# Expert weights of a three-layer kernel loaded from two DMA queues in place of one

## The chip, the cores and the metric

The kernel runs on one core of a Trainium2 chip. The core has five engines with instruction streams of their own: TensorE (PE, matrix products), VectorE (DVE), ScalarE (ACT), GpSimd (POOL) and SyncE (SP), which here does nothing but start DMA transfers. Engines wait for each other by semaphores. SP and ACT can each start transfers, on a DMA queue of their own; 16 DMA engines move the data. On-chip memory (SBUF) has 128 partitions. The metric is the device time of one execution in microseconds, the median of several runs.

## The reference

A block of three layers on `x` (2 x 128 tokens, width 1024), in float32: cross-attention over a context, a state-space mixer, and a mixture of experts. The change touches the last one alone:

```python
def _L0_ffn_ref(x, gate_w, w1, w2, shared_w1, shared_w2):
    # H, I, E, TOP_K = 1024, 704, 16, 6;  shared width 1408
    xf = x.reshape(-1, Hd)                                   # 256 tokens
    shared_out = _silu_and_mul(xf @ shared_w1.T) @ shared_w2.T
    probs = softmax(xf @ gate_w.T)
    routing_weights, selected = top_k(probs, TOP_K)
    combine = zeros((T, E)).at[arange(T)[:, None], selected].add(routing_weights)
    gate_up = einsum('th,teo->teo', xf, w1)                  # all 16 experts for all tokens
    ...
    moe_out = einsum('te,tei,ehi->th', combine, act, w2)
    return moe_out + shared_out
```

(`w1` is 16 x 1408 x 1024, `w2` is 16 x 1024 x 704.) All experts are computed for all tokens, and each weight is used once, so the stage reads all of its weights from HBM.

## The kernel before

The program is a chain of blocks: layer norm, attention, layer norm, mixer, layer norm, router, experts. Within a block each engine's program is written out by hand in Python; the order on an engine is the order in the text, and nothing reorders it. Float32 products are made of three float32r products each (high x high, low x high, high x low), so every weight tile is split into a high part (ScalarE) and a low part (VectorE or GpSimd).

**The expert stage** (`ffn_block`) takes the 16 experts two at a time: 8 pairs (`PAIRS`), and then the shared expert, of the same size as a pair. Each of these 9 parts has 1408 hidden columns in 11 blocks of 128 (`JB`), which makes 99 steps. A step needs a gate tile, an up tile (both from `w1`, "rows") and a down tile (from `w2`, "cols"). The weights have to be transposed on the way, which VectorE does in 32 x 32 blocks; for that the 128 partitions of a weight buffer are loaded as four groups of 32 (`Q`), quarter `a` on the partitions 32a to 32a+31, each by a transfer of its own:

- `ffn_load_rows` (L1319) starts four transfers of 256 KB into the slot `s` of `f.nat`: 32 partitions, 8 pieces of 1 KB in each. `f.nat` has three slots; step j uses slot j mod 3.
- `ffn_load_cols` (L1324) starts four transfers into a third of `f.nat_c`: 32 partitions, 32 pieces of 512 bytes in each (512 KB), or of 384 bytes (384 KB) for the last third. One such group serves four steps (the last one three).

**Who starts them.** SP alone (L1369 to L1387). At step j of a part it waits until VectorE has transposed both halves of the rows of step j (`turned`, L1373), then starts the rows of step j+2, and at j = 0, 4 and 8 also the next group of columns. At j = 9 and 10 the rows are those of the next part. The first loads of the stage (rows of steps 0 and 1, columns of the first four) are started by SP in the router block (L1197 to L1199).

**What a step does.** VectorE: transposes the rows when they have landed (`turn_rows`, L1469: half w = 0 for the gate, w = 1 for the up tile) and the columns (`turn_cols`, L1479) into `f.wt`, subtracts for the low parts (L1484), multiplies the up product by the weighted silu (f_a, L1495), and subtracts for the low part of that (f_a_lo, L1499). ScalarE: copies `f.wt` to the high parts (`hi`, L1426, three a step), makes the high part of f_a (f_a_hi, L1439) and the silu (L1431). GpSimd: the low part of the up tile (L1397) and the silu times the routing weight (L1409). TensorE: the up product of step j, the gate product of step j+1, then the accumulation of step j into four banks (L1537 to L1542), which needs f_a_lo and the low part of the down tile.

ScalarE's order in a step, around the place of the change (L1437 to L1444):

```python
hi(step + 1, 1, slot(j + 1))                 # high part of the up tile of the next step
act.wait_ge(act_ready, step + 2)             # f_a of this step is there
act.activation(f.a_hi[:, :], f.a[:, :], ACT.Copy).then_inc(act_hi, 1)
hi(step + 1, 2, slot(j + 1))                 # high part of the down tile
silu(step + 1)
hi(step + 2, 0, slot(j + 2))                 # high part of the gate tile after that
```

Of the kernel before, what the change touches and what calls it, by code (L numbers as in the profile page):

```python
# [21 lines left out]
P = 128  # L22
# [14 lines left out]
JB = PAIR // P  # L37
PAIRS = EXPERTS // 2
Q = 32
QW = PAIR // 4  # L40
# [823 lines left out]
def mixer_block(nc, sem, in_proj, out_proj, t, m):  # L864
# [21 lines left out]
    W = 2  # L886
    CREDIT = 4

    with nc.Block() as block:
        @block.sync  # L890
        def _(sp):
# [14 lines left out]

            sp.wait_ge(turned, CREDIT + 1)
            load_rows(2, 0, 0)
# [392 lines left out]
def expert_rows(w1, q, j):  # L1301


    def src(a):
        return w1.rearrange("e (s o) h -> o (e s) h", s=4)[
            j * Q:(j + 1) * Q, bass.ds(q * 8, 8), a * 2 * P:(a + 1) * 2 * P]
    return src


def expert_cols(w2, q):  # L1310

    def src(a, col, n):
# [6 lines left out]
def ffn_load_rows(sp, f, s, src):  # L1319
    for a in range(4):  # L1320
        sp.dma_start(f.nat[a * Q:(a + 1) * Q, s, :, :], src(a)).then_inc(f.rows_loaded[s], 16)  # L1321


def ffn_load_cols(sp, f, c, src):  # L1324

    n = min(4, JB - 4 * c) * Q
    for a in range(4):
        sp.dma_start(f.nat_c[a * Q:(a + 1) * Q, c, :, 0:n], src(a, 4 * c * Q, n)).then_inc(f.cols_loaded[c], 16)  # L1328


def ffn_block(nc, sem, w1, w2, sw1, sw2, out, t, f, comb):
# [12 lines left out]
    cw_ready = sem("ffn_cw")  # L1344
    SHARED = PAIRS
    CREDIT = 6
    slot = ffn_slot

    def uses(s):
# [2 lines left out]
    def rows_landed(q, j):  # L1352

        q, j = q + j // JB, j % JB
        return q * (64 * uses(slot(j))) + 64 * (j // 3 + 1)

    with nc.Block() as block:
        @block.sync
        def _(sp):
            def shared_rows(j):  # L1360

                def src(a):
                    return sw1.rearrange("(s o) h -> o s h", s=8)[j * Q:(j + 1) * Q, :, a * 2 * P:(a + 1) * 2 * P]
                return src

            def shared_cols(a, col, n):
                return sw2.rearrange("(b p) i -> p b i", p=Q)[:, :, a * QW + col:a * QW + col + n]

            def pair(q, next_rows, next_cols):  # L1369
                for j in range(JB):  # L1370


                    sp.wait_ge(turned, 3 * (q * JB + j) + (2 + CREDIT))  # L1373
                    if j + 2 < JB:
                        ffn_load_rows(sp, f, slot(j + 2), shared_rows(j + 2) if q is SHARED else expert_rows(w1, q, j + 2))
                    elif next_rows is not None:
                        ffn_load_rows(sp, f, slot(j + 2), next_rows(j + 2 - JB))
                    cols = shared_cols if q is SHARED else expert_cols(w2, q)
                    if j in (0, 4):
                        ffn_load_cols(sp, f, 1 + j // 4, cols)  # L1380
                    elif j == 8 and next_cols is not None:
                        ffn_load_cols(sp, f, 0, next_cols)

            with sp.Fori(0, PAIRS - 1) as q:
                pair(q, lambda j: expert_rows(w1, q + 1, j), expert_cols(w2, q + 1))
            pair(PAIRS - 1, shared_rows, shared_cols)
            pair(SHARED, None, None)  # L1387
# [31 lines left out]
        @block.scalar  # L1419
        def _(act):  # L1420
            def hi(step, w, s):

                act.wait_ge(turned, 3 * step + (w + 1 + CREDIT))
                act.activation(f.w_hi[:, s, w, :], f.wt[:, w, :], ACT.Copy).then_inc(w_hi_done, 1)  # L1426

            def silu(step):
                act.wait_ge(gate_filled, step + 1)
                act.wait_ge(sgc_ready, step + 1)  # L1430
                act.activation(f.sg[:, :], GBK[:, 0:TOK], ACT.Silu).then_inc(silu_done, 1)  # L1431

            def pair(q, last=False):
                for j in range(JB):
                    step, left = q * JB + j, JB - 1 - j if last else JB
                    if left:
                        hi(step + 1, 1, slot(j + 1))  # L1437
                    act.wait_ge(act_ready, step + 2)
                    act.activation(f.a_hi[:, :], f.a[:, :], ACT.Copy).then_inc(act_hi, 1)  # L1439
                    if left:  # L1440
                        hi(step + 1, 2, slot(j + 1))
                        silu(step + 1)
                    if left > 1:
                        hi(step + 2, 0, slot(j + 2))  # L1444
            act.sem_inc(silu_done, 1)
            act.sem_inc(sgc_ready, 1)
            for w in range(3):
                hi(0, w, 0)
            silu(0)
            hi(1, 0, 1)  # L1450
            with act.Fori(0, PAIRS) as q:
                pair(q)
            pair(SHARED, last=True)

        @block.vector
# [319 lines left out]
```

## Time and profile before

| | |
|---|---|
| median of 3 runs | 2328.29 us (2328.27 to 2331.62) |
| the profiled execution: its span, first to last instruction | 2329.2 us |
| mean granted clock of TensorE | 0.966 of full speed |
| TensorE busy | 2080.0 us (89%) |
| VectorE / ScalarE / GpSimd busy | 1563.4 / 951.3 / 770.7 us |
| DMA: all from SP's queue | 260.62 MB, 55.4% of the 16 engines' time |
| of that for the experts: rows and columns | 352 + 44 transfers of 256 KB, 72 of 512 KB, 36 of 384 KB |
| the expert stage | from about 1394 us to the end |

The profile is of one execution. Busy shares are means over stages with different limits; what bounds the expert stage is seen in windows of that stage, in the waits within it, and in the distance from step to step. A wait is put down to the operation that released it. DMA share is the time that packets took over that of 16 engines; since packets overlap a little it can exceed 1.

### The profile page before, as it was taken

The page shows a single profiled execution, that of the slowest core. Times are in us where ns is not written, and L with a number is a line of the kernel's source. Part 1 is how long each engine was busy: PE and PEld are TensorE (multiplying, and loading weights), DVE is VectorE, ACT ScalarE, POOL GpSimd, SP SyncE. Part 2 cuts the span into 40 slices and gives each one's busy share as a digit, 9 for nine tenths or more (in the row PEclk, how much of TensorE's full clock was granted, in tenths as well). Part 3 has the DMA queues.
Part 4 walks back from the last instruction along what each step waited for, and adds up shares of the span by engine and source line. Part 5 has one row for each costly group of instructions (what it writes and reads, how often), then busy time and mean ns, then how long its engine had stood idle before and what let it go on. Part 6 is the DMA issues. An engine that isn't in the chain of part 4 may idle for free. (4 is left out here: it accounts for less than half of the span.)

```text
span 2329.2 us, 38212 instructions
## 1 busy us (share of the span) xinstructions
PE 2080.0 (89%) x13302; PEld 1848.1 (79%) x13302; DVE 1563.4 (67%) x2506; ACT 951.3 (41%) x1355; POOL 770.7 (33%) x501
## 2 busy tenths in 40 slices
PE   5999999699999972799999969999989899998988
PEld 4888888588888861688787848888889888888987
DVE  4345444535454451799999958887888888787886
ACT  3445444334444440343443324444434444443443
POOL 1123112112231210466666613333333333333332
PEclk9999999899999985899999979999999999999999
DMA  4111211211112112445545349999899999989994
GB/s 139 38 63 45 72 45 59 100 55 45 63 53 64 36 42 38 117 117 127 128 115 135 91 80 177 162 162 180 157 169 175 171 164 172 174 156 170 172 167 90
DMA packets 351532, 261.19 MB, mean 112 GB/s; under 512 B 68800, under 2 KB 342208, under 8 KB 351488
## 3 DMA queue, kind: packets, MB, share of 16 engines
q1 hardware_dynamic: 351488, 260.62, 55.4%
q8 instruction: 26, 0.43, 0.1%
q14 instruction: 18, 0.15, 0.0%
HBM read 259.51 MB, written 1.05 MB: 112 GB/s over the span
## 5 line engine op out<-in xcount | busy, mean ns | idle before, releaser
L1426 ACT ACTIVATE f_w_hi<-f_wt 128x1024 fp32r<-128x1024 f32 x297 | 315.2, 1061 | 465.5 <-DVE f_wt L1469 404.0
L70 PE MATMUL bank<-t_xn_hi,f_w_hi 128*128 128x256 f32 x1584 | 445.8, 281 | 19.9 <-DVE f_w_lo L1484 19.9
L71 PE MATMUL bank<-t_xn_lo,f_w_hi 128*128 128x256 f32 x1584 | 443.4, 280 | 0.0
L72 PE MATMUL bank<-t_xn_hi,f_w_lo 128*128 128x256 f32 x1584 | 443.3, 280 | 0.0
L1397 POOL TENSOR_TENSOR f_w_lo<-f_wt,f_w_hi 128x1024 fp32r<-128x1024 f32 x99 | 237.7, 2401 | 538.5 <-ACT f_w_hi L1426 538.5
L70 PEld LDWEIGHTS bank<-t_xn_hi,f_w_hi 128*128 128x128 f32 x1584 | 299.6, 189 | 28.1 <-DVE f_w_lo L1484 23.9
L71 PEld LDWEIGHTS bank<-t_xn_lo,f_w_hi 128*128 128x128 f32 x1584 | 299.8, 189 | 3.9
L1469 DVE STREAM_TRANSPOSE f_wt<-f_nat 128x512 f32<-128x512 f32 x396 | 256.3, 684 | 66.3 <-DMA f_nat<-in_L_ffn_w 50.0
L72 PEld LDWEIGHTS bank<-t_xn_hi,f_w_lo 128*128 128x128 f32 x1584 | 299.5, 189 | 0.0
L238 POOL TENSOR_TENSOR a_w_lo<-a_w_nat,a_w_hi 128x2048 fp32r<-128x2048 f32 x32 | 147.6, 4613 | 379.7 <-ACT a_w_hi L289 373.2
L1484 DVE TENSOR_TENSOR f_w_lo<-f_wt,f_w_hi 128x1024 fp32r<-128x1024 f32 x198 | 241.9, 1237 | 4.0 <-ACT f_w_hi L1426 3.0
L70 PE MATMUL bank<-a_ctx_hi,a_kv_hi 128*128 128x512 f32 x512 | 204.8, 400 | 10.1 <-issue 8.2
L70 PE MATMUL bank<-f_w_hi,f_a_hi 128*128 128x512 f32 x396 | 165.8, 419 | 42.9 <-DVE f_a_lo L1499 38.6
L72 PE MATMUL bank<-a_ctx_hi,a_kv_lo 128*128 128x512 f32 x512 | 201.1, 393 | 0.0
L71 PE MATMUL bank<-a_ctx_lo,a_kv_hi 128*128 128x512 f32 x512 | 200.9, 392 | 0.0
L72 PE MATMUL bank<-f_w_hi,f_a_lo 128*128 128x512 f32 x396 | 158.8, 401 | 0.0
L71 PE MATMUL bank<-f_w_lo,f_a_hi 128*128 128x512 f32 x396 | 158.3, 400 | 0.0
L70 PE MATMUL bank<-t_xn_hi,m_w_hi 128*128 128x256 f32 (+1 forms) x536 | 155.8, 291 | 1.9 <-DVE m_w_lo L1024 1.9
L71 PE MATMUL bank<-t_xn_lo,m_w_hi 128*128 128x256 f32 (+1 forms) x536 | 152.5, 285 | 0.0
L72 PE MATMUL bank<-t_xn_hi,m_w_lo 128*128 128x256 f32 (+1 forms) x536 | 152.4, 284 | 0.0
L394 DVE TENSOR_TENSOR a_v_lo<-bank,a_v_hi 128x512 fp32r<-128x512 f32 x64 | 44.3, 692 | 138.4 <-ACT a_v_hi L308 138.4
L1499 DVE TENSOR_TENSOR f_a_lo<-f_a,f_a_hi 128x256 fp32r<-128x256 f32 x99 | 134.0, 1354 | 0.5 <-ACT f_a_hi L1439 0.5
(239 smaller groups left out, 4691.8 us busy)
## 6 DMA issues: line engine op xcount, KB each, us to landing
f_nat<-in_L_ffn_w SPq DMA_DIRECT2D x352, 256.0 KB, 5.8
m_nat<-in_L_attn_in_proj_w SPq DMA_DIRECT2D x256, 128.0 KB, 4.4
f_nat_c<-in_L_ffn_w SPq DMA_DIRECT2D x64, 512.0 KB, 11.7
a_w_nat<-in_L_xattn_Wq SPq DMA_DIRECT2D x16, 1024.0 KB, 5.2
a_w_nat<-in_L_xattn_Wo SPq DMA_DIRECT2D x16, 1024.0 KB, 4.9
m_nat_c<-in_L_attn_out_proj_w SPq DMA_DIRECT2D x32, 512.0 KB, 5.4
f_nat_c<-in_L_ffn_w SPq DMA_DIRECT2D x32, 384.0 KB, 8.6
f_nat<-in_L_ffn_shared_w SPq DMA_DIRECT2D x44, 256.0 KB, 6.8
```

Source lines behind the costliest of these rows:

```text
L70: pe.matmul(out, sh, mh, start=first and i == 0, stop=False)
L71: pe.matmul(out, sh, ml, start=False, stop=False)
L72: mm = pe.matmul(out, sl, mh, start=False, stop=last and i == n - 1)
L238: pool.tensor_tensor(lo, nat, hi.bitcast(F32), ALU.subtract).then_inc(sem_done, 1)
L394: dve.tensor_tensor(a.v_lo[at], R[:, :].rearrange("p (r d) -> p r d", r=4), a.v_hi[at].bitcast(F32), ALU.subtract).then_inc(vt_lo, 1)
L1397: pool.tensor_tensor(f.w_lo[:, s, 1, :], f.wt[:, 1, :], f.w_hi[:, s, 1, :].bitcast(F32), ALU.subtract).then_inc(lo_pool, 1)
L1426: act.activation(f.w_hi[:, s, w, :], f.wt[:, w, :], ACT.Copy).then_inc(w_hi_done, 1)
L1469: ins = dve.transpose(f.wt[:, w, :].rearrange("p (k b o) -> p b k o", k=KD, b=4)[:, 2 * e:2 * e + 2], f.nat[:, slot(j), at:at + 2, :].rear ...
L1484: dve.tensor_tensor(f.w_lo[:, s, w, :], f.wt[:, w, :], f.w_hi[:, s, w, :].bitcast(F32), ALU.subtract).then_inc(lo_dve, 1)
L1499: dve.tensor_tensor(f.a_lo[:, :], f.a[:, :], f.a_hi[:, :].bitcast(F32), ALU.subtract).then_inc(act_lo, 1)
```

## The change

The rows and columns of the expert stage are loaded from two queues. The two load functions take an engine and a list of quarters. A new function `load_after(eng, quads, q, j)` holds what SP did at step j. SP calls it, behind the same wait as before, for the quarters 0 and 1 (partitions 0 to 63); ACT calls it for the quarters 2 and 3 (partitions 64 to 127), behind the `hi` of the up tile of step j, which itself waits for the same count of `turned`. The semaphores of the landing still count four transfers. ACT's loop over the parts is one shorter and its last expert pair is written out behind it, since the next part's weights come from another tensor there. The first loads, in the router block, stay all on SP.

```diff
+    SP_QUADS, ACT_QUADS = (0, 1), (2, 3)
...
+    def load_after(eng, quads, q, j):
...
+        if j + 2 < JB:
+            ffn_load_rows(eng, f, slot(j + 2), rows(j + 2), quads)
+        elif next_rows is not None:
+            ffn_load_rows(eng, f, slot(j + 2), next_rows(j + 2 - JB), quads)
+        if j in (0, 4):
+            ffn_load_cols(eng, f, 1 + j // 4, cols, quads)
+        elif j == 8 and next_cols is not None:
+            ffn_load_cols(eng, f, 0, next_cols, quads)
...
                     sp.wait_ge(turned, 3 * (q * JB + j) + (2 + CREDIT))
-                    if j + 2 < JB:
...
+                    load_after(sp, SP_QUADS, q, j)
...
                         hi(step + 1, 1, slot(j + 1))
+                        if j + 1 < JB:
+                            load_after(act, ACT_QUADS, q, j + 1)
+                        else:
+                            load_after(act, ACT_QUADS, SHARED if isinstance(q, int) else q + 1, 0)
                     act.wait_ge(act_ready, step + 2)
...
             for w in range(3):
                 hi(0, w, 0)
+                if w == 1:
+                    load_after(act, ACT_QUADS, 0, 0)
             silu(0)
             hi(1, 0, 1)
-            with act.Fori(0, PAIRS) as q:
+            with act.Fori(0, PAIRS - 1) as q:
                 pair(q)
+            pair(PAIRS - 1)
             pair(SHARED, last=True)
```

What this makes of the instruction streams is seen best in the parts that are written out, where no register instructions stand between. SP before, from the end of the loop into the last expert pair (f_nat are the rows, f_nat_c the columns; a row with "x4" is four such instructions):

```order
L1384 COMPARE_AND_BRANCH
L1321 DMA f_nat<-in_L_ffn_w 32x8x256 x4
L1328 DMA f_nat_c<-in_L_ffn_w 32x32x128 x4
L1321 DMA f_nat<-in_L_ffn_w 32x8x256 x16
L1328 DMA f_nat_c<-in_L_ffn_w 32x32x96 x4
```

SP after, the same place:

```order
L1395 COMPARE_AND_BRANCH
L1321 DMA f_nat<-in_L_ffn_w 32x8x256 x2
L1328 DMA f_nat_c<-in_L_ffn_w 32x32x128 x2
L1321 DMA f_nat<-in_L_ffn_w 32x8x256 x8
L1328 DMA f_nat_c<-in_L_ffn_w 32x32x96 x2
```

Every group has half its transfers left on SP, in the same order.

ACT before, from the end of the loop into the shared part (f_w_hi is `hi`, f_sg the silu):

```order
L1426 ACTIVATE f_w_hi<-f_wt 128x1024
L1439 ACTIVATE f_a_hi<-f_a 128x256
L1426 ACTIVATE f_w_hi<-f_wt 128x1024
L1431 ACTIVATE f_sg<-bank 128x256
L1426 ACTIVATE f_w_hi<-f_wt 128x1024 x2
```

ACT after, a step with columns in the last expert pair (the second f_w_hi of the first row is that of the up tile):

```order
L1437 ACTIVATE f_w_hi<-f_wt 128x1024 x2
L1321 DMA f_nat<-in_L_ffn_w 32x8x256 x2
L1328 DMA f_nat_c<-in_L_ffn_w 32x32x96 x2
L1454 ACTIVATE f_a_hi<-f_a 128x256
L1437 ACTIVATE f_w_hi<-f_wt 128x1024
L1442 ACTIVATE f_sg<-bank 128x256
```

The two, or in a step with columns four, transfers stand between the high part of the up tile and f_a_hi.

## Rows read from the trace of the kernel before

**Rows 1.** Page, part 2: busy tenths and GB/s in 40 slices of 58 us.

```profile
PE   5999999699999972799999969999989899998988
DMA  4111211211112112445545349999899999989994
GB/s 139 38 63 45 72 45 59 100 55 45 63 53 64 36 42 38 117 117 127 128 115 135 91 80 177 162 162 180 157 169 175 171 164 172 174 156 170 172 167 90
```

**Rows 2.** Waits, expert stage: who waits <- for whom: us in total, times, longest.

```profile
DVE f_wt L1469 <- DMA f_nat<-in_L_ffn_w: 50.0, 16, 4.9
...
DVE f_wt L1469 <- DMA f_nat<-in_L_ffn_shared_w: 6.9, 3, 3.1
```

**Rows 3.** Timeline, VectorE: start us, length us, line, operation, [idle before <- releaser].

```profile
1404.66 0.38 DVE L1495 TENSOR_TENSOR f_a<-bank,f_sgc 128x256 f32<-128x256 f32 x1
...
1723.39 0.42 DVE L1495 TENSOR_TENSOR f_a<-bank,f_sgc 128x256 f32<-128x256 f32 x1 [1.19 <-PE bank L72]
...
1729.50 1.30 DVE L1469 STREAM_TRANSPOSE f_wt<-f_nat 128x512 f32<-128x512 f32 x2 [3.44 <-DMA f_nat<-in_L_ffn_w]
...
1734.30 0.39 DVE L1495 TENSOR_TENSOR f_a<-bank,f_sgc 128x256 f32<-128x256 f32 x1
...
1744.16 0.42 DVE L1495 TENSOR_TENSOR f_a<-bank,f_sgc 128x256 f32<-128x256 f32 x1 [1.17 <-PE bank L72]
...
1752.81 0.42 DVE L1495 TENSOR_TENSOR f_a<-bank,f_sgc 128x256 f32<-128x256 f32 x1 [1.17 <-PE bank L72]
...
2318.93 0.42 DVE L1495 TENSOR_TENSOR f_a<-bank,f_sgc 128x256 f32<-128x256 f32 x1 [4.76 <-PE bank L72]
```

**Rows 4.** Windows: us; PE, PEld, DVE, ACT, POOL busy; granted clock, DMA share, GB/s.

```profile
1633.50:1645.00 11.50, 9.77 (x58) 8.89 (x59) 8.70 (x11) 3.87 (x6) 4.58 (x3) 0.85 0.73 143
...
1747.00:1773.00 26.00, 25.78 (x181) 23.80 (x181) 22.47 (x28) 12.00 (x16) 9.45 (x6) 1.00 1.06 178
```

**Rows 5.** Windows: Wq in attention (727), then the stage's first columns.

```profile
727.00:728.50 1.50, 1.50 (x8) 1.16 (x7) 0.30 (x1) 0.00 (x0) 0.00 (x0) 1.00 1.04 359
...
1374.50:1375.00 0.50, 0.47 (x5) 0.15 (x2) 0.00 (x0) 0.00 (x0) 0.00 (x0) 1.00 1.21 209
1375.50:1379.50 4.00, 0.27 (x2) 0.17 (x2) 2.66 (x10) 0.69 (x4) 0.00 (x0) 1.00 1.22 176
1380.50:1381.00 0.50, 0.05 (x1) 0.00 (x0) 0.47 (x2) 0.00 (x0) 0.00 (x0) 0.50 1.18 210
1386.50:1387.00 0.50, 0.50 (x3) 0.41 (x2) 0.00 (x0) 0.00 (x0) 0.00 (x0) 0.50 1.15 236
```

**Rows 6.** Timeline of SP's queue (length is the issue's); then all column issues, min/median/max.

```profile
1705.25 1.83 SPq L1321 DMA_DIRECT2D f_nat<-in_L_ffn_w  x4
1707.29 7.90 SPq L1328 DMA_DIRECT2D f_nat_c<-in_L_ffn_w  x4
...
1707.29 0.96 SPq L1328 DMA_DIRECT2D f_nat_c<-in_L_ffn_w  x2
...
1715.49 2.59 SPq L1321 DMA_DIRECT2D f_nat<-in_L_ffn_w  x1
...
1745.14 6.78 SPq L1328 DMA_DIRECT2D f_nat_c<-in_L_ffn_w  x4
...
L1328 SPq DMA_DIRECT2D f_nat_c<-in_L_ffn_w x92: 316/1185/4640, 1397.3 to 2159.3; - x92
```

**Rows 7.** Timeline, a plain step: ScalarE, VectorE, TensorE around f_a_lo.

```profile
1760.32 1.06 ACT L1426 ACTIVATE f_w_hi<-f_wt 128x1024 fp32r<-128x1024 f32 x1 [2.51 <-DVE f_wt L1469]
...
1761.92 0.42 ACT L1439 ACTIVATE f_a_hi<-f_a 128x256 fp32r<-128x256 f32 x1 [0.54 <-DVE f_a L1495]
...
1762.96 1.20 DVE L1499 TENSOR_TENSOR f_a_lo<-f_a,f_a_hi 128x256 fp32r<-128x256 f32 x1
...
1763.94 0.28 PE L72 MATMUL bank<-t_xn_hi,f_w_lo 128*128 128x256 f32 x1
...
1764.30 0.47 PE L70 MATMUL bank<-f_w_hi,f_a_hi 128*128 128x512 f32 x1
```

More of the change, by code:

```diff
@@ L1316, in expert_cols, with ffn_load_rows, ffn_load_cols @@
     return src
[L1319 to L1324, printed above, removed]
+def ffn_load_rows(eng, f, s, src, quads=range(4)):
+    for a in quads:
+        eng.dma_start(f.nat[a * Q:(a + 1) * Q, s, :, :], src(a)).then_inc(f.rows_loaded[s], 16)
+def ffn_load_cols(eng, f, c, src, quads=range(4)):
     n = min(4, JB - 4 * c) * Q
-    for a in range(4):
-        sp.dma_start(f.nat_c[a * Q:(a + 1) * Q, c, :, 0:n], src(a, 4 * c * Q, n)).then_inc(f.cols_loaded[c], 16)
+    for a in quads:
+        eng.dma_start(f.nat_c[a * Q:(a + 1) * Q, c, :, 0:n], src(a, 4 * c * Q, n)).then_inc(f.cols_loaded[c], 16)
 def ffn_block(nc, sem, w1, w2, sw1, sw2, out, t, f, comb):
@@ L1355, in rows_landed, with shared_rows, src, shared_cols @@
         return q * (64 * uses(slot(j))) + 64 * (j // 3 + 1)
+    def shared_rows(j):
+        def src(a):
+            return sw1.rearrange("(s o) h -> o s h", s=8)[j * Q:(j + 1) * Q, :, a * 2 * P:(a + 1) * 2 * P]
+        return src
+    def shared_cols(a, col, n):
+        return sw2.rearrange("(b p) i -> p b i", p=Q)[:, :, a * QW + col:a * QW + col + n]
+    def load_after(eng, quads, q, j):
+        if q is SHARED:
+            rows, cols, next_rows, next_cols = shared_rows, shared_cols, None, None
+        else:
+            rows, cols = (lambda n: expert_rows(w1, q, n)), expert_cols(w2, q)
+            if isinstance(q, int) and q == PAIRS - 1:
+                next_rows, next_cols = shared_rows, shared_cols
+            else:
+                next_rows, next_cols = (lambda n: expert_rows(w1, q + 1, n)), expert_cols(w2, q + 1)
+        if j + 2 < JB:
[6 more added lines that the diff above has]
+            ffn_load_cols(eng, f, 0, next_cols, quads)
     with nc.Block() as block:
@@ L1359, in _, with pair @@
         def _(sp):
[L1360 to L1369, printed above, removed]
+            def pair(q):
                 for j in range(JB):
                     sp.wait_ge(turned, 3 * (q * JB + j) + (2 + CREDIT))
-                    if j + 2 < JB:
[L1375 to L1382, printed above, removed]
+                    load_after(sp, SP_QUADS, q, j)
             with sp.Fori(0, PAIRS - 1) as q:
-                pair(q, lambda j: expert_rows(w1, q + 1, j), expert_cols(w2, q + 1))
-            pair(PAIRS - 1, shared_rows, shared_cols)
-            pair(SHARED, None, None)
+                pair(q)
+            pair(PAIRS - 1)
+            pair(SHARED)
             for b in range(BATCH):
@@ L1437, in pair @@
                         hi(step + 1, 1, slot(j + 1))
+                        if j + 1 < JB:
+                            load_after(act, ACT_QUADS, q, j + 1)
+                        else:
+                            load_after(act, ACT_QUADS, SHARED if isinstance(q, int) else q + 1, 0)
                     act.wait_ge(act_ready, step + 2)
@@ L1448, in _ @@
                 hi(0, w, 0)
+                if w == 1:
+                    load_after(act, ACT_QUADS, 0, 0)
             silu(0)
             hi(1, 0, 1)
-            with act.Fori(0, PAIRS) as q:
+            with act.Fori(0, PAIRS - 1) as q:
                 pair(q)
+            pair(PAIRS - 1)
             pair(SHARED, last=True)
```

## The prediction, made before the changed kernel ran

> **What bounds the kernel now.** I read the slices first. TensorE is at 9 tenths in most slices, but only from the 25th slice on (the expert stage, from about 1394 us) are the DMA engines at 9 too, moving 156 to 180 GB/s [rows 1]. So that stage has two candidates, and its 99 steps must be looked at one by one.
>
> The first operation of every step that needs the "up" product is VectorE's f_a. Its starts give the step time [rows 3]: 1752.81 less 1744.16 is 8.65 us, and three such steps in a row keep TensorE busy for 25.78 of 26 us at a granted clock of 1.00 [rows 4]. A plain step is therefore TensorE's. From the first f_a (1404.66) to the last (2318.93) are 914.3 us for 98 steps; at 8.65 they would take 847.7. **66.6 us are lost**, and the question is to whom.
>
> The waits say so: VectorE's transposes wait for the weights' DMA 50.0 + 6.9 = 56.9 us, in 19 waits [rows 2]. One of them stands in [rows 3]: the transpose at 1729.50 waited 3.44 us; the two steps around it took 10.91 and 9.86 us, 3.5 us more than two plain ones. The other 9.7 us come behind such waits: the step after some stalls runs at a granted clock of 0.85 (between the two levels, 1.2 and 2.4 GHz, so part of the stretch at the lower), after an idle TensorE [rows 4].
>
> Why are the weights late? Each step asks for 1.05 MB of rows; three steps in eleven ask for a column group too, of 2.10 MB (or 1.57). SP's queue shows it [rows 6]: four rows at 1705.25, four columns at 1707.29, the next step's rows from 1715.49. These 4.19 MB had landed at 1729.50, 24.25 us after the first issue: 173 GB/s. They were wanted at 1726.06 (1729.50 less the wait), after 20.8 us. **A rate up by 17%, to 201 GB/s, would remove the stall.** The group of 1.57 MB (issued at 1745.14 [rows 6]) makes no stall: TensorE is not idle behind it [rows 4].
>
> Is 173 GB/s the engines' limit? Wq, also 1 KB pieces but over all 128 partitions in one transfer, moves 359 GB/s [rows 5]. The rows and columns go as four transfers of 32 partitions each, one behind the other in one queue. A column quarter of 0.52 MB takes 3 us at 176 GB/s, and the rate jumps to 209 to 236 for half a microsecond at 1374.5, 1380.5 and 1386.5, 6 us apart, so once in two quarters [rows 5]: it jumps where the stream passes from partitions 0-63 to 64-127 or back, and not between the two quarters of one half (one window over such a place, 1375.5 to 1379.5, has 176). I read this as each half of the partitions having a path of its own, of some 180 GB/s, of which the single queue fills one at a time.
>
> The Trainium skill ("SBUF — State Buffer", Door 1: The DMA port swizzle) gives a cause: partitions 0 to 31 reach the same eight DMA ports as 0 to 63, and 64 to 127 the other eight. The jumps above agree.
>
> **The change, part by part.**
>
> 1. *Two queues.* Quarters 0 and 1 stay on SP, 2 and 3 go to ACT; bytes, sizes and trigger (the count `turned`) stay. Both queues then have work for different halves at the same time. Bounds of the rate: below, no change (173); above, the 128-partition row (359). I take well over the 201 needed, nearer the upper row, since the jumps at the half switch show that the other half accepts data while the first drains. Then all DMA stalls go: -56.9 us. With TensorE no longer idle, most of the 9.7 us of slower clock go as well. I keep 3 us for the first steps, which follow the router's idle TensorE: the loads of the first step stay on SP, unchanged. Sum: -63.6. What is late next: TensorE itself, 8.65 us a step.
>
> 2. *Removed from SP.* Half its issues. SP waits only for `turned`, nobody waits for SP but through the DMAs, so this alone is worth nothing.
>
> 3. *Added to ACT.* Two row issues in each of 97 steps, two column issues more in 26 of them (three in an expert pair, two in the shared part), each with a register instruction or so, between f_w_hi of the "up" weights and f_a_hi. On SP four row issues with a free queue took 1.83 us, 0.5 us each [rows 6]; no row of before has them on ACT. Place in a plain step [rows 7]: f_w_hi starts 1760.32, f_a_hi 1761.92, and f_a_hi (0.42 us) is not needed before VectorE starts f_a_lo at 1762.96. The issues may thus take until 1762.54, 2.22 us after f_w_hi's start. This cover matters: TensorE's last gate matmul starts at 1763.94, the accumulation only at 1764.30, just behind f_a_lo's end (1762.96 + 1.20 = 1764.16) [rows 7], so beyond 2.22 us every delay is TensorE's. Behind the issues on ACT stand f_a_hi, f_w_hi of the columns and the silu, for which VectorE, GpSimd and TensorE wait. Two issues are 1.0 us: hidden. Four are 2.0: hidden by 0.2, if ACT's sequencer issues while f_w_hi runs. If it waits for f_w_hi to end (1.06 us), two still fit, and four are 0.85 us over, 26 times: 22 us. Lower bound 0; nothing here can gain. I take 0.2 us each, 5 us, nearer to SP's row than to the other end.
>
> 4. *The last expert pair is unrolled on ACT.* SP had that already with loops and none of its rows shows a gap for it; I cost it at nothing.
>
> **The sum.** The profiled execution's span is 2329.2 us: 2329.2 - 63.6 + 5 = 2270.6. The span is 0.9 above the median of the runs (2328.29), so I give **2270 us**, 2.5% faster. The forecast's own range: all 66.6 gone and ACT free, 2262; ACT at 22 us, 2287; with a stall or two left, 2290.
>
> **The rivals.**
>
> *The halves still take turns.* One queue already keeps the 16 DMA engines busy, to a share of 1.2 [rows 5]. If they serve two queues in turn and in step with each other, both halves are never written at once, and the rate is as now: 2328. For it: nothing in the trace has two queues at work. Against it: the jumps. The chance is 0.12.
>
> The skill speaks for this rival: "DMA: Bandwidth & Descriptors" (Issuing engines are not separate DMA queues; Rules for kernel authors) holds that issuing from several engines only saves issue time and that two halves serialize, and "SBUF — State Buffer" (Can I just issue two DMAs to hit both halves?) gives 6% more for two over one. No run here shows two queues. By 6% the 24.25 us would become 22.9, the stall 2.1 in place of 3.44, and the time about 2302, an estimate from that page.
>
> *A partial overlap.* The rate rises by half of what is needed, 8%: 24.25 becomes 22.45 us, a stall of 1.65 in place of 3.44, so about half of the 66.6 stays: 2300. Same rows; chance 0.10.
>
> *ACT is held in the issue (slower).* With a full queue an issue does not return: the four columns at 1707.29 took 7.90 us, the next row issue 2.59 [rows 6], and the median column issue of the stage is 1.19. SP could stand that, ACT can't. With columns at SP's 1.98 us each, a column step has 1.0 + 3.95 = 4.95 us of issues, 2.7 beyond the cover of 2.22; 26 times that is 71 us. If the stalls go all the same, 2336; if the rate stays too, which is when the queue is full, up to 2399. It outweighs the gain of 63.6 from 2.4 us beyond the cover, that is from about 1.8 us for a column issue. For it: SP's rows. Against it: each queue now holds half as much (two rows and two columns), and on SP the first two columns behind four rows went through in 0.96 us before the queue held it [rows 6]. Chance 0.16, with slower issues on ACT than on SP for other reasons included.
>
> **How the numbers follow.** Forecast 0.62 (2262 to 2290), partial 0.10 (2290 to 2323), turns 0.12 (within 5 us of 2328), held 0.16 (2333 and up). A measurement of this kernel can tell about 0.2%, 5 us, from no change. Faster: 0.62 + 0.10 = 0.72; same 0.12; slower 0.16. The range reaches from 2258 (a little below the forecast's bound, for plain steps a shade under 8.65) to 2332: 0.62 + 0.10 + 0.12 = 0.84.
>
> **What would show it.** Right: stage windows with 250 GB/s or more while both queues work, no DMA wait of VectorE over 1 us after the first pair, f_a 8.65 us apart in all eleven steps, the time of four rows and four columns to landing about halved. Wrong in step 1: the rate after a column group still 175 to 190, waits of 3 us. Wrong in step 3: f_a_hi starting more than 2.22 us behind f_w_hi, DMA issues of over 1 us in ACT's rows, TensorE idle before the accumulation, f_a more than 8.65 apart in the three column steps of a pair and not in the others. Wrong in the sum: no stall, but plain steps longer than 8.65 us, or a granted clock under 1.00 where TensorE has no idle time.

## The result, and the profile after

The changed kernel takes **2271.13 us** (median of 4 runs, 2268.20 to 2271.36) against 2329.95 us for the kernel before, run beside it: a ratio of 0.9739, 95% interval 0.9723 to 0.9754. The forecast was 2270 us. The profiled execution has a span of 2269.5 us (its time is 2271.22) at a mean granted clock of 0.961 (before 2329.2 and 0.966).

The page of the changed kernel: the 40 slices (now of 57 us), two queues with their packets, MB and share of the 16 engines' span, and the chain that ended last, by engine.

```profile
PE   4999999789999994399999986999999999999998
DMA  4111121222111102445555517577776877768782
GB/s 134 47 58 53 52 68 37 79 75 74 46 48 63 50 34 26 103 112 128 122 124 125 124 52 150 158 185 194 177 189 159 196 188 181 180 162 203 176 194 76
...
q1 hardware_dynamic: 244640, 184.84, 32.5%
q10 hardware_dynamic: 106848, 75.78, 13.6%
...
PE 37%; DVE 1%; issue 1%; ACTq 0%; ACT 0%; DVEq 0%
```

Against [rows 1]: in the expert stage, from the 25th slice on, the DMA engines stand mostly at 7 tenths (5 to 8) where they stood at 9, and move 150 to 203 GB/s where it was 156 to 180. They do the same work sooner and then pause. ACT's queue (q10) carries 75.78 MB. The chain that ended last, as far as the profile follows it (39% of the span), is almost TensorE alone.

The waits of the expert stage after (in all, times, longest), from the third line of the list on:

```profile
DVE f_a L1513 <- PE bank L72: 119.5, 98, 4.7
...
DVE f_wt L1487 <- DVEq L1524: 9.4, 1, 9.4
PE bank L70 <- DVE f_a_lo L1517: 4.7, 5, 2.0
ACT f_a_hi L1454 <- issue: 4.2, 2, 2.4
```

The two lines of [rows 2], 56.9 us in 19 waits of VectorE for a DMA, have no counterpart: no line of the list names a DMA. VectorE now waits in every step for TensorE (98 times, f_a).

VectorE's timeline after: the first f_a of the stage, four in the middle, and the last.

```profile
1408.97 0.39 DVE L1513 TENSOR_TENSOR f_a<-bank,f_sgc 128x256 f32<-128x256 f32 x1
...
1705.39 0.42 DVE L1513 TENSOR_TENSOR f_a<-bank,f_sgc 128x256 f32<-128x256 f32 x1 [1.21 <-PE bank L72]
...
1714.01 0.42 DVE L1513 TENSOR_TENSOR f_a<-bank,f_sgc 128x256 f32<-128x256 f32 x1 [1.18 <-PE bank L72]
...
1722.68 0.42 DVE L1513 TENSOR_TENSOR f_a<-bank,f_sgc 128x256 f32<-128x256 f32 x1 [1.20 <-PE bank L72]
1731.33 0.42 DVE L1513 TENSOR_TENSOR f_a<-bank,f_sgc 128x256 f32<-128x256 f32 x1 [1.21 <-PE bank L72]
...
2259.28 0.42 DVE L1513 TENSOR_TENSOR f_a<-bank,f_sgc 128x256 f32<-128x256 f32 x1 [4.68 <-PE bank L72]
```

The column group that stalled in [rows 3] is the first of a pair, 2.10 MB. In the middle of the stage after the change it is issued at 1688.0. The steps that stand where [rows 3] had 10.91 and 9.86 us, the third and fourth from that issue on, take 8.62 and 8.67 us (from 1705.39), and the step behind the next group (1.57 MB, issued at 1722.6) takes 8.65. From the first f_a to the last are 850.3 us for 98 steps, against 914.3 before: **64.0 us less**, and 2.6 above 98 times 8.65.

Ahead of the first f_a the profiled execution lost 4.3 us (1408.97 instead of 1404.66), and that is not all spread between executions. Three stretches separate the four kernels with all transfers on SP (before, and experiments 2 to 4 below) from the eight with issues on ScalarE (after, and the others), without an overlap:

- from VectorE's L1063 to L1095, in the mixer: 394.8 to 394.9 us against 395.4 to 395.7 (after: 0.85 more than before);
- from L1095 to L1241, in the router: 20.55 to 20.65 us against 22.01 to 22.31 (1.38 more). TensorE's small products there run at a granted clock of 0.50 from 1369.5 to 1372.7 before, and from 1372.7 to 1377.5 after;
- from the first transpose of the stage to the first f_a: 12.48 to 12.53 us against 12.92 and more (0.40 more). ScalarE's first issues stand here.

So 2.6 of the 4.3 us come with the change, most of it in blocks whose code the diff doesn't touch. Whether it is the issues on ScalarE or the longer program with its unrolled pair, no run separates, and why the clock stays low for longer is open. The other 1.7 us I take as spread between executions. The sum closes: 2329.2 - 64.0 + 4.3 = 2269.5.

Windows after: one in which both queues carry columns; one in which ACT's is empty; two behind the issue of the 2.10 MB group; and the stretch of time that had a clock of 0.85 in [rows 4].

```profile
1728.50:1732.00 3.50, 3.50 (x32) 3.50 (x32) 2.29 (x5) 1.27 (x2) 0.70 (x1) 1.00 1.17 323
1704.00:1705.00 1.00, 1.00 (x11) 1.00 (x10) 0.18 (x1) 0.78 (x1) 0.00 (x0) 1.00 1.08 177
...
1688.00:1696.00 8.00, 7.94 (x56) 7.25 (x56) 7.53 (x9) 3.37 (x5) 3.70 (x3) 1.00 1.05 208
1696.00:1702.00 6.00, 5.89 (x41) 5.28 (x40) 5.32 (x7) 3.56 (x5) 3.16 (x2) 1.00 1.16 291
...
1633.50:1645.00 11.50, 11.46 (x87) 10.80 (x86) 9.12 (x13) 5.05 (x6) 3.40 (x3) 1.00 0.84 193
```

The queues in the first of these windows, 3.5 us long:

```profile
DMA packets 2992, 1.13 MB, mean 323 GB/s; under 512 B 2992, under 2 KB 2992, under 8 KB 2992
## 3 DMA queue, kind: packets, MB, share of 16 engines
q10 hardware_dynamic: 1617, 0.61, 63.6%
q1 hardware_dynamic: 1375, 0.52, 53.8%
```

Two queues on different halves of the partitions move 323 GB/s here, 174 and 149 each, where the single queue had 176 [rows 5]; with ACT's queue empty SP's has 177 as before. The share of the engines is the same 1.1 to 1.2 in both, so that share says nothing of the rate. With rows and columns mixed the rate is lower: 208 for 8 us behind the issue of the 2.10 MB group, then 291. TensorE is busy in all these windows, at a granted clock of 1.00.

A column step (1.57 MB) on ScalarE, GpSimd and VectorE after (ACTq are ScalarE's DMA issues), one timeline for each engine:

```profile
1721.51 1.06 ACT L1437 ACTIVATE f_w_hi<-f_wt 128x1024 fp32r<-128x1024 f32 x1 [2.51 <-DVE f_wt L1487]
1721.65 0.89 ACTq L1321 DMA_DIRECT2D f_nat<-in_L_ffn_w  x2
1722.72 1.06 ACTq L1328 DMA_DIRECT2D f_nat_c<-in_L_ffn_w  x2
1723.89 0.42 ACT L1454 ACTIVATE f_a_hi<-f_a 128x256 fp32r<-128x256 f32 x1 [1.32 <-DVE f_a L1513]
...
1722.65 2.41 POOL L1408 TENSOR_TENSOR f_w_lo<-f_wt,f_w_hi 128x1024 fp32r<-128x1024 f32 x1 [4.64 <-ACT f_w_hi L1437]
...
1724.35 0.99 DVE L1517 TENSOR_TENSOR f_a_lo<-f_a,f_a_hi 128x256 fp32r<-128x256 f32 x1
```

The first issue starts at 1721.65, while f_w_hi runs (1721.51 to 1722.57), and the fourth ends at 1723.78. f_a_hi starts 2.38 us after f_w_hi, 0.16 past the 2.22 that the prediction allowed, and still the next f_a comes 8.65 us after this one. Experiments 9 and 10 say why.

### The profile page after: what moved, and what is told of

It reads as the page before. It is cut to its first block and busy times, and to the rows that moved or that the text cites. A ratio compares the mean times of both kernels' runs of the same rounds, so it can differ in the third digit from the quotient of the medians.

```text
span 2269.5 us, 38168 instructions
## 1 busy us (share of the span) xinstructions
PE 2067.8 (91%) x13302; PEld 1839.7 (81%) x13302; DVE 1543.9 (68%) x2506; ACT 954.8 (42%) x1355; POOL 765.8 (34%) x501
## 3 DMA queue, kind: packets, MB, share of 16 engines
q10 hardware_dynamic: 106848, 75.78, 13.6%
## 5 line engine op out<-in xcount | busy, mean ns | idle before, releaser
L70 PE MATMUL bank<-f_w_hi,f_a_hi 128*128 128x512 f32 x396 | 162.8, 411 | 10.4 <-DVE f_a_lo L1517 4.7
L382 DVE TENSOR_TENSOR a_k_lo<-bank,a_k_hi 128x512 fp32r<-128x512 f32 x64 | 44.3, 692 | 133.0 <-ACT a_k_hi L294 133.0
## 6 DMA issues: line engine op xcount, KB each, us to landing
f_nat_c<-in_L_ffn_w SPq DMA_DIRECT2D x34, 512.0 KB, 11.8
```

Source lines behind the costliest of these rows:

```text
L70: pe.matmul(out, sh, mh, start=first and i == 0, stop=False)
L382: dve.tensor_tensor(a.k_lo[:, at], J[ch % 2][:, :], a.k_hi[:, at].bitcast(F32), ALU.subtract).then_inc(k_lo, 1)
```

## The experiments

The theory: a stream of 32-partition transfers is limited by the half of the partitions that it writes, to some 180 GB/s; what helps is that both halves are written at once, and ScalarE's issues are hidden as long as they return quickly. The rivals: it is the second queue as such; the order of the quarters as such; or something that the issues on ScalarE or SP do.

**1. Two queues on the same half.** SP takes the quarters 0 and 2, ScalarE 1 and 3, so that first both write partitions 0 to 63, then both 64 to 127.

```diff
-    SP_QUADS, ACT_QUADS = (0, 1), (2, 3)
+    SP_QUADS, ACT_QUADS = (0, 2), (1, 3)
```

> The changed kernel with the quarters dealt out otherwise: SP has quarters 0 and 2, ACT 1 and 3. The two queues are as many and as full as before, but at the same moment both write the same half of the partitions (0 and 1, then 2 and 3). Theory (each half has a path of its own, of about 180 GB/s): while both queues work the rate is near 190 and not 290 GB/s, VectorE waits for the rows again, about 3 us twice in an expert pair, and the time is 2310 to 2335 us. Rival 1 (two queues are faster as such, whatever they write): 290 GB/s, no wait, 2271. Rival 2 (the gain is SP's issue time, halved): 2271 too.

Measured: 2294.62 us, ratio 0.9859 (0.9843 to 0.9875). Windows of a column group:

```profile
1736.00:1738.50 2.50, 2.50 (x23) 2.50 (x23) 1.33 (x4) 1.06 (x1) 0.03 (x1) 1.00 1.30 186
1738.50:1740.00 1.50, 1.50 (x15) 1.50 (x14) 1.50 (x3) 0.42 (x1) 1.50 (x1) 1.00 1.21 295
1740.50:1742.00 1.50, 1.43 (x10) 1.16 (x9) 1.50 (x3) 1.02 (x2) 0.65 (x2) 1.00 1.30 184
```

Two queues, each with 0.23 MB in the first window, and 186 GB/s together: no more than one queue alone. In the second window they move 295, which I read as one queue being a quarter ahead, so that the halves differ. The stalls come back in part: VectorE waits 16.3 + 3.2 us for the weights. So it isn't the second queue as such. The theory's rate held; its time (2310 and more) was too high, by that reading because a queue that runs ahead makes the halves differ for a part of each group.

**2. One queue, quarters in the order 0, 2, 1, 3.** The kernel before with another order in both load functions, so that the half changes after each quarter.

```diff
-    for a in range(4):
+    for a in (0, 2, 1, 3):
```

> The kernel before, all on SP, with the order of the four quarters 0, 2, 1, 3 in place of 0, 1, 2, 3. The stream passes from one half of the partitions to the other at each transfer, twice as often as before. Theory: the jumps to 210 to 236 GB/s come twice as often, the mean rate of a column group rises from 173 to 185 or so, the wait of 3.4 us shrinks to about 2, the time is 2295 to 2315. Rival 1 (two queues as such) and rival 2 (issue time): nothing changes, 2328.

Measured: 2313.46 us, ratio 0.9937 (0.9920 to 0.9953); VectorE waits 34.4 + 6.0 us for the weights in place of 56.9. It is inside the theory's range, near its upper end.

**3. One queue, cut finer.** The kernel before, each transfer cut in two, in the order of quarters 0, 2, 0, 2, 1, 3, 1, 3; the counts of the landing semaphores doubled.

```diff
+ORDER = [(a, h) for pair in ((0, 2), (1, 3)) for h in range(2) for a in pair]
...
-    for a in range(4):
+    for a, h in ORDER:
```

> The kernel before, all on SP, each transfer cut in two (128 KB of rows, 256 KB of columns) and the halves of the partitions alternating at each (quarters 0, 2, 0, 2, 1, 3, 1, 3). The stream changes the half four times as often as before, and SP has twice the issues. Theory: at this grain the transfer behind can start on its half while the one ahead still drains, the rate is 200 to 290 GB/s, most waits go, and the time is 2268 to 2300 with one queue only. Rival 1 (it takes two queues): the rate stays at 175 to 190, 2320 to 2330. Rival 2 (SP's issue time is what held the loads back): twice the issues, slower than 2328.

Measured: 2277.04 us, ratio 0.9781 (0.9765 to 0.9798). A window of the middle of the stage:

```profile
1701.00:1707.50 6.50, 6.42 (x47) 5.90 (x46) 4.86 (x7) 3.31 (x5) 3.15 (x2) 1.00 1.13 253
```

One queue moves 253 GB/s here, the waits of 56.9 us are down to 11.8 + 1.6, and nine tenths of the gain are there with SP alone. The second queue is one way to have both halves written, not the cause.

**4. No columns.** The kernel before without the loads of the column groups after the first (the first group's weights are used in all steps).

```diff
-                    if j in (0, 4):
-                        ffn_load_cols(sp, f, 1 + j // 4, cols)
...
-                c, jj = j % JB // 4, j % JB % 4
+                c, jj = 0, j % JB % 4
```

> The kernel before, all on SP, in which the first column group is loaded once and used in all steps; the column weights of the others are not loaded (that part of the computation is left out). Rows as before. It shows the time without the DMA stalls and without any issue on ACT. Theory (after the change the stage is TensorE's alone, at 8.65 us a step, and the issues on ACT cost nothing): 2265 to 2272, the same as the changed kernel within 0.2%. Rival (the changed kernel still pays for the issues on ACT, the 5 us of the prediction or more, or for DMA): 2262 or less, 0.3% and more below the changed kernel.

Measured: 2265.18 us, ratio 0.9732 (0.9716 to 0.9748). The first f_a is at 1402.82, the last at 2252.01: 849.2 us for the 98 steps, with a third of the stage's traffic gone and no issue on ScalarE. The changed kernel has 850.3. So the columns' loads and ScalarE's issues together cost it about 1.1 us in these steps; the rest is TensorE's pace in this order of the work. The medians are further apart, 2265.18 and 2271.13 us, 0.26%, between what the theory and the rival wanted. The difference lies ahead of the first f_a: 6.2 us in the two profiled executions, of which 2.7 are the three stretches named above that every kernel with issues on ScalarE has longer.

**5. Twice the issues on ScalarE.** The kernel after, each of ScalarE's transfers cut in two; bytes and places are the same.

```diff
     for a in quads:
-        eng.dma_start(f.nat[a * Q:(a + 1) * Q, s, :, :], src(a)).then_inc(f.rows_loaded[s], 16)
+        for k in (slice(0, 4), slice(4, 8)) if a >= 2 else (slice(0, 8),):
+            eng.dma_start(f.nat[a * Q:(a + 1) * Q, s, k, :], src(a)[:, k, :]).then_inc(f.rows_loaded[s], 16)
```

> The kernel after, with each of ScalarE's transfers cut in two (half the pieces each, same bytes, same places): four row issues in a step in place of two, eight issues in a column step in place of four. It measures the cover of 2.22 us that the prediction gave ScalarE's issues. Theory (the cover exists and ends): in the kernel after an issue on ScalarE took 0.37 us (rows) to 0.46 us (columns), so plain steps have about 1.5 to 2.0 us of issues, still hidden, and column steps 8 x 0.43 = 3.4 us, 1.2 us past the cover, or up to 1.8 us past it at 0.5 us each: 26 times that is 31 to 47 us, time 2300 to 2318. Rival A (other slack stands behind the cover, the column step takes it from the plain steps around it, as in the kernel after, where f_a_hi came 0.5 us later in a column step and the next f_a was still 8.65 us away): 2271 to 2280. Rival B (twice the transfers slow the transfers themselves): DMA waits of VectorE return, 2290 or more; with one queue cut fine, twice the issues did not slow them.

Measured: 2383.41 us, ratio 1.0230 (1.0213 to 1.0247): worse than every expectation. ScalarE in a column step:

```profile
1766.77 1.06 ACT L1440 ACTIVATE f_w_hi<-f_wt 128x1024 fp32r<-128x1024 f32 x1 [2.50 <-DVE f_wt L1490]
1766.91 1.94 ACTq L1322 DMA_DIRECT2D f_nat<-in_L_ffn_w  x4
1769.04 2.85 ACTq L1330 DMA_DIRECT2D f_nat_c<-in_L_ffn_w  x4
1772.01 0.42 ACT L1457 ACTIVATE f_a_hi<-f_a 128x256 fp32r<-128x256 f32 x1 [4.18 <-issue]
```

TensorE's windows there:

```profile
1766.00:1772.00 6.00, 4.69 (x41) 4.48 (x39) 2.31 (x4) 1.06 (x1) 2.41 (x1) 1.00 0.68 172
1772.00:1776.00 4.00, 2.97 (x7) 2.37 (x8) 3.54 (x5) 2.69 (x4) 0.73 (x1) 0.65 1.19 263
```

In plain steps four row issues take 1.85 us and nothing is late (8.3 to 9.0 us a step): the theory's cover is real. In column steps the eight issues take 4.98 us, not 3.4, and f_a_hi starts 5.24 us after f_w_hi. TensorE goes idle, and behind that its granted clock is 0.65 for 4 us, a mean of the two levels (1.2 and 2.4 GHz), which costs 0.35 x 4 = 1.4 us. Such steps take 11.0 to 15.3 us. The size was wrong in two places: the fourth column issue is held (1.0 us here, the others 0.45), and the clock was left out. No line of the waits names a DMA, so rival B falls, and A with it.

**6. All on ScalarE.** One queue again, ScalarE's, with the four quarters in their order; SP issues none.

```diff
-    SP_QUADS, ACT_QUADS = (0, 1), (2, 3)
+    ACT_QUADS = (0, 1, 2, 3)
```

> All four quarters of rows and columns issued by ScalarE, none by SP, in the order 0, 1, 2, 3 of the kernel before. One queue again, but on the engine that has other work. Theory (what counts is which halves are written at once, and a full queue holds the engine that issues): the rate falls back to 173 to 180 GB/s, the DMA stalls come back (2328 if that is all), and since the queue is now full, column issues on ScalarE take 1.2 us or more at the median, 4 us at most, which delays f_a_hi past its cover in column steps: 2340 to 2400. This is the rival that the prediction called ACT held in the issue, with the rate unchanged. Rival (an issue on ScalarE never holds it): 2328. Rival (ScalarE's queue is by itself faster than SP's): about 2271.

Measured: 2487.20 us, ratio 1.0673 (1.0655 to 1.0691), above the theory's 2340 to 2400. ScalarE in a column step:

```profile
1804.05 1.06 ACT L1427 ACTIVATE f_w_hi<-f_wt 128x1024 fp32r<-128x1024 f32 x1 [2.51 <-DVE f_wt L1477]
1804.18 1.89 ACTq L1321 DMA_DIRECT2D f_nat<-in_L_ffn_w  x4
1806.26 6.98 ACTq L1328 DMA_DIRECT2D f_nat_c<-in_L_ffn_w  x4
1813.35 0.42 ACT L1444 ACTIVATE f_a_hi<-f_a 128x256 fp32r<-128x256 f32 x1 [8.24 <-issue]
```

The issues cost here what they cost on SP in [rows 6] (1.83 and 7.90), but there they hold no engine that computes, and here f_a_hi comes 9.30 us after f_w_hi. The rival "ACT is held in the issue" of the prediction is real; it came here with all four quarters in ScalarE's queue, and the change leaves two there. A trap in reading: the waits of this run name no DMA at all. The loss stands as "issue" ahead of f_a_hi, because the steps have become so long that the weights are in time.

**7. Rows split, columns all on SP** (e7_rows_only). One part of the change alone.

```diff
+        quads = range(4) if quads is SP_QUADS else ()
         if j in (0, 4):
             ffn_load_cols(eng, f, 1 + j // 4, cols, quads)
```

> The kernel after with the columns back on SP: rows split (0, 1 on SP, 2, 3 on ScalarE), all four column quarters on SP. One part of the change alone. Theory (only the rate over the 20.8 us between the first row issue of a column step and the need for the next rows counts): SP's queue has 0.52 + 2.10 + 0.52 = 3.15 MB to land before the next rows are complete, at 176 to 190 GB/s 16.6 to 17.9 us, less than 20.8, so no or few stalls: 2271 to 2280. Rival (both groups must be split, the columns being the larger): stalls of about 1.5 to 3 us remain at column steps, 2295 to 2315. Without column issues on ScalarE a cost of those would show as a time below that of the kernel after, by up to 5 us.

Measured: 2326.73 us, ratio 0.9987 (0.9978 to 0.9997), 62 us above 98 plain steps, where before it was 66.6: next to nothing is left of the gain. Both ranges missed. The issues ahead of a stall, ScalarE's and then SP's:

```profile
1711.82 0.83 ACTq L1321 DMA_DIRECT2D f_nat<-in_L_ffn_w  x2
...
1704.38 8.44 SPq L1328 DMA_DIRECT2D f_nat_c<-in_L_ffn_w  x4
```

What the queues moved from 1712 to 1717 us, and then from 1717.5 to 1720.5:

```profile
DMA packets 1787, 0.90 MB, mean 181 GB/s; under 512 B 22, under 2 KB 1787, under 8 KB 1787
...
q1 hardware_dynamic: 1787, 0.90, 122.0%
...
DMA packets 674, 0.56 MB, mean 185 GB/s; under 512 B 31, under 2 KB 674, under 8 KB 674
...
q10 hardware_dynamic: 457, 0.45, 90.9%
q1 hardware_dynamic: 217, 0.10, 24.6%
```

ScalarE's rows were issued at 1711.82. From 1712 to 1717 only SP's queue (q1) moves data, at 181 GB/s; then ScalarE's rows go almost alone, at 185, with little of the columns beside them. I had counted each queue by itself. In fact the rows that should have filled the other half stood behind the columns of the first queue, and nothing overlapped: the first issue to the end of the stall is 24.2 us (1703.33 to 1727.52), as long as the 24.25 before. From 1703 to 1715 SP's queue moved 1.59 MB, its two rows (0.52) and two column quarters, so until about 1715 it wrote partitions 0 to 63 while ScalarE's rows, for 64 to 127, waited. Two queues with work for different halves are thus not enough by themselves. Why a queue with work is not served for 5 us, I can't say from these runs.

**8. As 7, but with the columns cut in halves and their order 0, 2, 0, 2, 1, 3, 1, 3.**

```diff
-    for a in quads:
-        eng.dma_start(f.nat_c[a * Q:(a + 1) * Q, c, :, 0:n], src(a, 4 * c * Q, n)).then_inc(f.cols_loaded[c], 16)
+    for a, k in ((0, 0), (2, 0), (0, 16), (2, 16), (1, 0), (3, 0), (1, 16), (3, 16)) if len(quads) else ():
+        eng.dma_start(f.nat_c[a * Q:(a + 1) * Q, c, k:k + 16, 0:n],
+                      src(a, 4 * c * Q, n)[:, k:k + 16, :]).then_inc(f.cols_loaded[c], 16)
```

> As e7_rows_only (rows on two queues, columns all on SP), but SP sends the columns as eight halves of a quarter, in the order of quarters 0, 2, 0, 2, 1, 3, 1, 3. In e7_rows_only the columns alone moved 174 to 177 GB/s, and ScalarE's rows, issued at 1711.8, moved nothing before 1717.5, when SP's third column quarter was nearly through. Theory (the loss of e7_rows_only is the column stream, which writes one half of the partitions at a time, and ScalarE's rows waiting behind it): columns at 230 to 250 GB/s, most stalls gone, 2271 to 2290. Rival A (rows of the one queue behind columns of the other are the cause by themselves, whatever the order of the columns): 2315 to 2330. Rival B (eight column issues of half the size hold SP longer than before, so its next rows start later): 2295 to 2315.

Measured: 2290.82 us, ratio 0.9838 (0.9821 to 0.9854), so 36 of the 56 us that experiment 7 lost against the kernel after come back with the order of the columns alone. VectorE's waits for a DMA are 17.1 + 3.5 us (44.5 for the experts' rows in 7). The direction is the theory's, the time 0.8 us past its range. The rate fell short: 300 and 265 GB/s, rows included, in the first 4 us of a column group (1694 to 1698), then 194 to 198 until 1704, where 230 to 250 were expected. The remaining 20 us stay with that, with the rows' place behind the columns, or with SP's longer issues, which this run doesn't separate.

**9. f_a_lo ahead of the columns' transpose.** The kernel after, two statements of VectorE in the other order, to see whether the 8.65 us are all TensorE's.

```diff
-                    if left:
-                        turn_cols(q, j + 1)
                     dve.wait_ge(act_hi, step + 1)
                     dve.tensor_tensor(f.a_lo[:, :], f.a[:, :], f.a_hi[:, :].bitcast(F32),
                                       ALU.subtract).then_inc(act_lo, 1)
+                    if left:
+                        turn_cols(q, j + 1)
```

> The kernel after, with VectorE making f_a_lo right after f_a and before it transposes the columns of the next step (two lines in the other order). It asks whether the step that is left is all TensorE's own work: in a plain step of the kernel before TensorE's last gate matmul began at 1763.94 and the accumulation only at 1764.30, behind f_a_lo's end. Theory (TensorE waits 0.1 to 0.25 us in each step for f_a_lo): steps of 8.41 to 8.55 us in place of 8.65, 10 to 24 us less: 2247 to 2261. Rival A (the wait is a pause between groups of matmuls that f_a_lo does not end): 2271. Rival B (VectorE now waits 0.5 to 0.7 us for f_a_hi, and the transposes of the columns come later, for which ScalarE, GpSimd and then TensorE wait): 2275 to 2330.

Measured: 2420.90 us, ratio 1.0392 (1.0374 to 1.0409); every step is 10.22 us. GpSimd and VectorE in one of them, in order of time:

```profile
1755.83 2.36 POOL L1408 TENSOR_TENSOR f_w_lo<-f_wt,f_w_hi 128x1024 fp32r<-128x1024 f32 x1 [3.47 <-ACT f_w_hi L1437]
...
1756.28 2.19 DVE L1515 TENSOR_TENSOR f_a_lo<-f_a,f_a_hi 128x256 fp32r<-128x256 f32 x1 [1.31 <-ACT f_a_hi L1454]
...
1758.39 1.23 DVE L1497 STREAM_TRANSPOSE f_wt<-f_nat_c 128x1024 f32<-128x1024 f32 x1
```

Slower as in rival B, but far above its 2275 to 2330, and for a reason I hadn't seen: f_a_lo takes 2.19 us when it starts just behind GpSimd's f_w_lo, and ends 0.28 after it. In the kernel after, in the column step shown above, it started 1.7 us into f_w_lo, took 0.99 and ended at 1725.34, 0.28 behind f_w_lo's end (1725.06). In experiment 5, in the step shown, it ran at 1772.46 with GpSimd idle and took 0.43.

**10. GpSimd's f_w_lo behind f_a_lo.** The kernel after, with one wait more on GpSimd.

```diff
                     if not (last and j == JB - 1):
+                        pool.wait_ge(act_lo, step + 1)
                         split_up(step + 1, slot(j + 1))
```

> The kernel after, with one wait more: GpSimd starts the low part of the up tile (f_w_lo) only when VectorE has made f_a_lo. In the kernel after f_a_lo ended 0.29 us after GpSimd's f_w_lo in the steps looked at (1751.28 against 1750.99, 1759.95 against 1759.66) whatever its own start, with lengths of 1.15 and 0.99 us; behind a late f_a_hi, with GpSimd idle, it took 0.43. Theory (VectorE's f_a_lo is held while GpSimd's f_w_lo runs, and that is what ends TensorE's wait in each step; it also gave ScalarE's issues more cover than the prediction counted): f_a_lo takes 0.4 us and ends 0.7 us earlier, steps of 8.35 to 8.45 us, 2240 to 2252. Rival A (f_a_lo's length has another cause, or TensorE has no real pause there): 2271. Rival B (GpSimd's f_w_lo, now 1.0 to 1.4 us later, is late for TensorE's next up product, or holds VectorE's own low parts instead): 2275 or more.

Measured: 2286.78 us, ratio 0.9825 (0.9808 to 0.9841). f_a_lo in the whole stage (lengths min/median/max in ns), here and then in the kernel after:

```profile
L1518 DVE TENSOR_TENSOR f_a_lo<-f_a,f_a_hi x97: 424/426/427, 1406.6 to 2257.3; 128x256 fp32r<-128x256 f32 x97
```

```profile
L1517 DVE TENSOR_TENSOR f_a_lo<-f_a,f_a_hi x98: 426/1168/2179, 1410.7 to 2252.2; 128x256 fp32r<-128x256 f32 x98
```

VectorE's low parts of the gate and down tiles (busy us, mean ns), here and then in the kernel after:

```profile
L1503 DVE TENSOR_TENSOR f_w_lo<-f_wt,f_w_hi 128x1024 fp32r<-128x1024 f32 x198 | 410.3, 2110 | 4.2 <-ACT f_w_hi L1438 4.2
```

```profile
L1502 DVE TENSOR_TENSOR f_w_lo<-f_wt,f_w_hi 128x1024 fp32r<-128x1024 f32 x198 | 241.0, 1246 | 3.5 <-ACT f_w_hi L1437 3.4
```

The cause is confirmed: f_a_lo takes 0.43 us in every step. The gain isn't there, by rival B's second half: VectorE's own low parts are now held, 2.11 us in place of 1.25 each, 169 us in all. VectorE has no idle time left ahead of f_a, the plain steps are 8.6 us by VectorE, and with f_a_hi needed at once most column steps take 9.85 (9.3 behind the group of 1.57 MB). In that order ScalarE's issues are no longer covered.

None of these beats the changed kernel while it computes everything.

## Why the prediction was right

*Step 1, two queues, -63.6 us.* The stage lost 64.0. Of the 3 us kept for the first steps about 2 are there: the first eleven steps take 97.2 us, the later parts 95.2. The waits of 56.9 us are gone to the last, and the stage's slower clock with them: 1.00 where it was 0.85. The mechanism (each half of the partitions by itself takes some 180 GB/s, and the single queue fills one at a time) is shown by experiments 1 to 3: two queues on one half 184 to 186 GB/s, one queue on alternating halves 253. The size of the rate was not hit. "Nearer the upper row" of 359 is right for columns beside columns (323), but not for the group that had stalled: four rows, four columns of 2.10 MB and the next four rows, 4.19 MB, went out from 1687.0 to 1696.4 and landed at most 10.4 us behind the last issue, at 1706.8. That is 19.8 us, 212 GB/s, in place of 24.25 and 173; another such group (1782.2) took 19.8 too, one at the end of a pair (1661.1) 17.7. The time was not "about halved", and 250 GB/s hold only in some of the windows. It was enough because 20.8 us and 201 GB/s were enough: the rows were wanted at 1707.97, 1.2 us after they had landed. The whole loss fell with a rise of a fifth, and the narrow margin was luck, not a term of the prediction.

*Step 2, SP's issues, 0.* Nothing contradicts it.

*Step 3, ScalarE's issues, 5 us.* This term was too large for the steps: about 1.1 us by experiment 4. Row issues took 0.37 us and column issues 0.46 at the median, in place of 0.5 each, and the issues run while f_w_hi does. Most of the 1.1 us lies in the first ten steps, where some of ScalarE's row issues were held, up to 1.32 us: three steps there take 9.13, 8.92 and 8.82 us. What the term doesn't have is the 2.6 us ahead of the first f_a that come with the change. The cover was also misread. f_a_lo's 1.20 us in [rows 7] I took for its own length, so that a delay of f_a_hi past 2.22 us would be TensorE's. It is 0.43 us of work and the rest of it a wait for GpSimd's f_w_lo: f_a_hi can start until about 2.9 us after f_w_hi, an estimate (in the step shown, f_a_lo has to start by 1724.9, f_a_hi by some 1724.4), before TensorE is late. Two of the early steps bear it out: f_a_hi 2.87 us behind f_w_hi (1473.16) cost nothing, 3.44 (1438.42) made the step of 9.13. The Trainium skill ("SBUF — State Buffer", SBUF: two separate sides) says that a VectorE instruction with two SBUF inputs and a GpSimd one that reads SBUF take the same port in turn, for a whole instruction each; f_a_lo beside f_w_lo and alone (1.17 and 0.43 us) agrees in the main. It ended 0.28 us behind f_w_lo though it needs 0.43 alone, so the turns aren't strict in the profile, whose GpSimd spans are rough.

*Step 4, the unrolled pair, 0.* The steps there have 8.65 us like the others. Whether the longer program is behind the 2.2 us in the mixer and the router stays open.

*The sum.* It came to 2270 with a stage too long by 5.4 us (58.6 forecast, 64.0 measured) and without the 4.3 us ahead of it, of which 2.6 come with the change and 1.7 are spread. The two nearly cancel, and that is luck: the time was hit better than its terms. The 0.9 us taken off from span to time had the wrong sign, too: the time of the profiled execution is 1.7 above its span (2271.22 and 2269.5).

*The rivals.* "The halves still take turns" fell to the window at 323 GB/s. The Trainium skill ("SBUF — State Buffer", Can I just issue two DMAs to hit both halves?) gives 6% for two transfers over one. That fell too, the measurement deciding: with two queues on different halves the rate rises from 177 to 323 GB/s in that window, and from 173 to 212 over the group that had stalled. "Partial overlap" is what experiments 1, 2 and 8 have, at 2291 to 2313 us. "ACT is held in the issue" fell for this change (the longest of ScalarE's 52 column issues was 0.71 us), but experiments 5 and 6 show it at full size, and at more than its price, since I had counted neither the clock behind each stall nor a queue that holds all four quarters.

## What to carry to other kernels

Where weights are loaded in transfers of 32 partitions, see to it that transfers for both halves of the partitions are under way at the same time, with two queues or with a fine alternating order in one; look at the GB/s of windows, since the DMA share reads full in either case, and compare groups of the same size, from the first issue to the last landing, with the time until they are wanted. Splitting only some of the groups can give nothing at all (experiment 7), so look in the trace which queue moves data when. Before DMA issues go to an engine that computes, find the operation behind them and how late it may start, and keep the queue short enough that no issue is held.

## What the runs showed of the hardware that I had not expected

- A VectorE subtraction of two SBUF tensors took 0.43 us alone, 1.17 at the median beside GpSimd's f_w_lo and 2.19 when it started just behind its start, ending 0.28 to 0.29 us after it in the steps that I looked at. The transposes (1.29 us for two) and f_a, one of whose inputs is a TensorE bank (0.42), kept their length. So an operation that looks like VectorE's work can be a wait.
- ScalarE's rows, issued while SP's queue was full of columns, moved no byte for 5 us and were then served almost alone (experiment 7), though side by side the queues share evenly (experiment 1: 0.23 MB each).
- An issue is held by something other than bytes alone: ScalarE's fourth column issue took 1.0 us when the same bytes went as eight transfers (experiment 5), and as four no column issue took over 0.71 us.
- Blocks ahead of the expert stage, with the same code, took about 2.2 us longer in each of the eight kernels that issue expert loads on ScalarE than in the four that don't; in the router the granted clock of 0.50 lasted 4.8 us after the change in place of 3.2.
